# Attention steps of a macaron block: variance roots on GpSimd, normalisation on ScalarE, experts from sorted maxima

## What was changed

VectorE keeps the statistics and aggregates them to mean and variance with one instruction for each tile. GpSimd takes the root (a power of -0.5 and one Newton step) and the bias -mean times root; ScalarE normalises with scale and bias, one instruction for each tile, ahead of its copy of the weighed values. In the second layer's routing the two best experts come from an instruction that sorts the eight largest values; ties are broken by a small addend. Places are reduced straight to whole numbers for both choices at once. The gathers are split two and two around the heads of keys and queries, and of a sequence's four scatters the last one is issued in the next step, behind the roots.

```diff
--- before.py
+++ after.py
@@ -94,11 +94,13 @@
         lg, lg2, eq = (sb(n, [P, W[0], E]) for n in ("lg", "lg2", "eq"))
         one = sb("one", [P, TOPK, NT, E])
         both = sb("both", [P, 2, W[0], E], F16)
+        tie_part, largest, order = sb("tie_part", [P, E]), sb("largest", [P, W[1], 8]), sb("order", [P, W[1], 8])
         m1, m2, pick, den = (sb(n, [P, W[0]]) for n in ("m1", "m2", "pick", "den"))
         edelta, e2 = sb("edelta", [P, 2, W[0]]), sb("e2", [P, 2, W[0]])
         tag = sb("tag", [P, TOPK, NT, 2])
         gate = tag[:, :, :, 1]
         places = sb("places", [P, W[0], E])
+        mine = sb("mine", [P, TOPK, W[1], E])
         taken = sb("taken", [P, E])
         slot = sb("slot", [P, TOPK, NT])
         slot_i = sb("slot_i", [P, TOPK, NT], I32)
@@ -122,7 +124,12 @@
         xg = sb("xg", [P, 2, SH, DW])
         meta = sb("meta", [P, TILES, SH, 2])
         y_row = sb("y_row", [P, 2, SH], I32)
-        held, idle, warm = sb("held", [P, 1]), sb("idle", [P, 1]), sb("warm", [P, 1])
+        warm = sb("warm", [P, 1])
+        mv = sb("mv", [P, 2 * NT_B, 2])
+        v_eps, v_half, v_root, v_sq, v_newton, v_rstd, m_less, m_bias = (
+            sb(n, [P, 2 * NT_B]) for n in ("v_eps", "v_half", "v_root", "v_sq", "v_newton", "v_rstd", "m_less", "m_bias"))
+        c_eps, c_root, c_half, c_less, c_three = (
+            sb(n, [P, 2 * NT_B]) for n in ("c_eps", "c_root", "c_half", "c_less", "c_three"))
         gh, gl = sb("gh", [P, 2, SLOT_T], F16), sb("gl", [P, 2, SLOT_T], F16)
         rh, rl = sb("rh", [P, 2, HC, SLOT_T], F16), sb("rl", [P, 2, HC, SLOT_T], F16)
 
@@ -232,7 +239,9 @@
         z_full, rh_done, rl0_done, rl1_done = (sem(n) for n in ("z_full", "rh_done", "rl0_done", "rl1_done"))
         y_full, y_done = sem("y_full"), sem("y_done")
         fetched, add_chain, added = [sem(f"fetched{u}") for u in range(YG)], sem("add_chain"), sem("added")
-        tagged, centred = sem("tagged"), sem("centred")
+        tagged, one_done = sem("tagged"), sem("one_done")
+        stats_done, aggr_done, root_chain, rstd_done = (
+            sem(n) for n in ("stats_done", "aggr_done", "root_chain", "rstd_done"))
         fetched_last = [sem(f"fetched_last{u}") for u in range(LAST_U)]
         out_stored = sem("out_stored")
         masks_chain, taken_done, wT_full, wT_done, masks_done = (
@@ -255,8 +264,9 @@
 
         MG_LINKS = 5
         LN_LINKS = 1 + 7 + 3 + 3 * NEWTON
-        ROUTE_LINKS = 12
-        PLACE_LINKS = 6
+        ROOT_LINKS = 8
+        ROUTE_LINKS, SORT_LINKS = 12, 4
+        PLACE_LINKS, SLOT_LINKS = 6, 3
         GATE_LINKS = 3
         SNAP_LINKS = 3
         TABLE_LINKS = 13
@@ -489,9 +499,11 @@
             nc.gpsimd.memset(strip16[:, :, :], 0.0).then_inc(masks_chain, 1)
             nc.gpsimd.memset(headrow[:, :], 1.0).then_inc(masks_chain, 1)
             nc.gpsimd.memset(ones[:, :], 1.0).then_inc(masks_chain, 1)
+            for a, v in ((c_eps, EPS), (c_root, -0.5), (c_half, -0.5), (c_less, -1.0), (c_three, 1.5)):
+                nc.gpsimd.memset(a[:, :], v).then_inc(masks_chain, 1)
             nc.gpsimd.memset(maskb[:, :, :], 0.0).then_inc(masks_chain, 1)
-            n[0] = 8
-            pool.wait_ge(masks_chain, 8)
+            n[0] = 13
+            pool.wait_ge(masks_chain, 13)
             s16 = strip16[:, :, :].rearrange("p g h -> p (g h)")
             for j in range(HP):
                 sj = slice(QB * j, QB * (j + 1))
@@ -530,7 +542,9 @@
             def attention_step(i, odd, fetch, project, middle, finish, route):
 
                 if project or route:
-                    norms(i, par(i, odd), project, route)
+                    roots(i, project, route)
+                if 0 <= i - 3:
+                    scatter(1, i - 3, 1 - par(i, odd), 3, 4)
                 if finish:
                     pool.wait_ge(ob_done, i)
                     nc.gpsimd.tensor_tensor(ahead[:, :], o_sb[:, S0_AT:S0_AT + NM], o_sb[:, MT_AT:MT_AT + NM],
@@ -545,6 +559,8 @@
                         mxd[:, :, :, :],
                         mx[:, :, :].rearrange("p g q -> p q g")[:, :, :, None].broadcast_to([P, NQ, HG, HP]),
                         strip[:, None, None, :].broadcast_to([P, NQ, HG, HP]), ALU.mult).then_inc(mxd_done, 1)
+                if 0 < i + 3 < B:
+                    gather(i + 3, 0)
                 if project:
                     u = 1 - par(i, odd)
                     pool.wait_ge(qk_done, 6 * (i + 1) + 6)
@@ -553,9 +569,9 @@
                     nc.gpsimd.tensor_tensor(q0[:, u, :, :], qrow[:, u, :, 0:1].broadcast_to([P, HG, NH]),
                                             strip16[:, :, :], ALU.mult).then_inc(bd_done, 1)
                 if 0 < i + 3 < B:
-                    gather(i + 3)
+                    gather(i + 3, 1)
                 if route:
-                    scatter(1, i - 2, par(i, odd))
+                    scatter(1, i - 2, par(i, odd), 0, 3)
 
             def merge(b, u):
 
@@ -590,57 +606,62 @@
                 settle()
                 nc.gpsimd.tensor_tensor(att[:, :, :], att[:, :, :], t2[:, :, :], ALU.add).then_inc(att_done, 1)
 
-            def norms(i, u, project, route):
-
-                b, m = i + 1, i - 2
-                if project:
-                    if not (isinstance(b, int) and b == 0):
-                        pool.wait_ge(aT_full, b)
-                if route:
-                    pool.wait_ge(scattered[u], scattered_by(m, u))
-                pool.wait_ge(ln_chain, (i + 4) * LN_LINKS)
-                nc.gpsimd.tensor_tensor(held[:, :], ones[:, :], ones[:, :], ALU.mult)
-                a = u * W[1]
-                parts = [(axn[:, :, :], b, 0, aln_done)] * project
-                parts += [(xn[:, a:a + NT_B, 0, 0:D - 1], m, NT_B, ln_done)] * route
-
-                def wide(v, at, n):
-                    return v[:, at:at + NT_B, None].broadcast_to([P, NT_B, n])
-
-                for out, n, at, _ in parts:
-                    last = nc.gpsimd.tensor_tensor(out, xres[:, bass.ds(n * NT_B, NT_B), 0:out.shape[2]],
-                                                   wide(mean, at, out.shape[2]), ALU.subtract)
-                last.then_inc(centred, 1)
-                pool.wait_ge(centred, i + 2)
-                for out, _, at, done in parts:
-                    nc.gpsimd.tensor_tensor(out, out, wide(rstd, at, out.shape[2]), ALU.mult).then_inc(done, 1)
-
-            def scatter(ffn, m, u):
+            def roots(i, project, route):
+
+                k = [(i + 1) * ROOT_LINKS]
+                at = slice(0 if project else NT_B, 2 * NT_B if route else NT_B)
+
+                def link(ins):
+                    ins.then_inc(root_chain, 1)
+                    k[0] = k[0] + 1
+
+                def settle():
+                    pool.wait_ge(root_chain, k[0])
+
+                def to(out, a, b, op):
+                    return nc.gpsimd.tensor_tensor(out[:, at], a[:, at], b[:, at], op)
+
+                pool.wait_ge(aggr_done, i + 2)
+                link(to(v_eps, mv[:, :, 1], c_eps, ALU.add))
+                link(to(m_less, mv[:, :, 0], c_less, ALU.mult))
+                settle()
+                link(to(v_root, v_eps, c_root, ALU.pow))
+                link(to(v_half, v_eps, c_half, ALU.mult))
+                settle()
+                link(to(v_sq, v_root, v_root, ALU.mult))
+                settle()
+                link(to(v_newton, v_sq, v_half, ALU.mult))
+                settle()
+                link(to(v_newton, v_newton, c_three, ALU.add))
+                settle()
+                link(to(v_rstd, v_root, v_newton, ALU.mult))
+                settle()
+                to(m_bias, m_less, v_rstd, ALU.mult).then_inc(rstd_done, 1)
+
+            def scatter(ffn, m, u, first, end):
 
                 if ffn == 0:
                     pool.wait_ge(ln_done, m + 1)
                     pool.wait_ge(slot_done, m + 1)
                 else:
                     pool.wait_ge(tagged, m + 1)
-                for t in range(W[ffn]):
-                    for k in range(TOPK):
-                        to, width = rows_in(ffn)
-                        n = m * W[ffn] + t
-                        pool.indirect_dma_start(
-                            to, bass.IndirectOffsetOnAxis(ap=slot_i[:, k, n:n + 1], axis=0),
-                            row_of(ffn, m, u, t, k)[:, 0:width], None
-                        ).then_inc(scattered[u] if ffn else group_scattered[m], 16)
-
-            def gather(m):
+                for t, k in [(t, k) for t in range(W[ffn]) for k in range(TOPK)][first:end]:
+                    to, width = rows_in(ffn)
+                    n = m * W[ffn] + t
+                    pool.indirect_dma_start(
+                        to, bass.IndirectOffsetOnAxis(ap=slot_i[:, k, n:n + 1], axis=0),
+                        row_of(ffn, m, u, t, k)[:, 0:width], None
+                    ).then_inc(scattered[u] if ffn else group_scattered[m], 16)
+
+            def gather(m, k):
 
                 u = m % YG
```

(88 more changed lines are left out.)

## What the kernel has to compute

```python
x = x + 0.5 * moe(layernorm(x))
x = x + attention(layernorm(x))      # 16 heads of 8; window of +-16, token 0 global both ways
x = x + 0.5 * moe(layernorm(x))

def layernorm(x): return (x - mean(x)) / sqrt(var(x) + 1e-5)
def moe(x):       # 8 experts, the best 2 of each token, hidden size 512
    logits = x @ Wr + br
    top_vals, top_idx = top_k(logits, 2)
    gate = softmax(logits, -inf outside top_idx)
    y = relu(x @ W1 + b1) @ W2 + b2          # for each expert
    return sum(y * gate, over experts)
```

## The kernel as it stood

| | before |
|---|---|
| time, median of 3 | 771.81 us |
| profiled execution, its span | 775.47 us, 773.7 us |
| VectorE (DVE) busy | 607.6 us (79%) |
| TensorE (PE) busy, mean granted clock | 560.2 us (72%), 0.907 |
| GpSimd (POOL) busy | 426.0 us (55%) |
| ScalarE (ACT) busy | 307.8 us (40%) |
| one step, 402 to 423 us: DVE, PE, POOL, ACT busy | 19.68, 17.11, 14.28, 10.79 us |

### Profiler output for the unedited kernel

How to read it: one execution, slowest core, us unless ns; L and a number is a source line. 1 busy time by engine, 2 the same in 40 slices (tenths; PEclk the granted TensorE clock), 3 DMA queues, 4 the chain that set the end, 5 groups by cost and what they waited for, 6 DMA issues and landing times.

```text
span 773.7 us, 25821 instructions
## 1 busy us (share of the span) xinstructions
PE 560.2 (72%) x9796; PEld 471.8 (61%) x9812; DVE 607.6 (79%) x1920; ACT 307.8 (40%) x755; POOL 426.0 (55%) x642
## 2 busy tenths in 40 slices
PE   0264089999955788788888878887863699999910
PEld 0263078899943566566666666675653488888810
DVE  6966977777735889999999899999975687777734
ACT  1131134455422445555444444455521245555500
POOL 8667878800123346666667667664455255665520
PEclk9999999999986899999999799998966599999965
DMA  8611135323310000000011111100000243333257
GB/s 232 218 44 50 58 104 165 105 83 90 85 54 20 26 16 23 22 27 27 24 30 30 30 31 30 30 26 13 10 22 22 56 120 103 85 85 85 71 146 200
DMA packets 66461, 52.20 MB, mean 67 GB/s; under 512 B 7493, under 2 KB 58949, under 8 KB 66343
## 3 DMA queue, kind: packets, MB, share of 16 engines
q1 hardware_dynamic: 57704, 32.78, 15.5%
q0 software_dynamic: 8640, 17.78, 7.3%
HBM read 27.38 MB, written 23.15 MB: 65 GB/s over the span
## 4 chain that ended last, share of the span: by engine, by line
PE 44%; DVE 38%; POOL 5%; issue 5%; DMA 3%; ACT 2%; SPq 1%; POOLq 0%; DVEq 0%
PE psum L1546 5%; PE psum L1568 5%; PE psum L1569 4%; PE psum L1567 4%; PE psum L1548 4%; PE psum L1547 4%; DVE w1f L1007 4%; DVE mx L959 3%; DVE w1f L965 3%; PE psum L1457 2%; DVE krow L982 2%; PE psum L1476 2%; PE psum L1535 2%; PE psum L1511 2%; DVE qrow L982 2%
## 5 line engine op out<-in xcount | busy, mean ns | idle before, releaser
L1198 DVE SCALAR_TENSOR_TENSOR rl<-psum,rh 128x512 f16<-128x512 f32 x156 | 104.7, 690 | 42.8 <-ACT rh L836 41.4
L1568 PE MATMUL psum<-w2l,rh 128*128 x624 | 115.7, 219 | 0.0
L1569 PE MATMUL psum<-w2h,rl 128*128 x624 | 115.7, 219 | 0.0
L836 ACT ACTIVATE rh<-psum 128x512 f16<-128x512 f32 x156 | 93.2, 597 | 51.3 <-PE psum L1548 46.9
L1567 PE MATMUL psum<-w2h,rh 128*128 x624 | 113.5, 219 | 0.0
L688 POOL DMA_INDIRECT result_rows<-ysb,y_row x78 | 74.7, 958 | 54.0 <-DVE ysb L1215 41.5
L1546 PE MATMUL psum<-gh,w1h 128*128 128x256 f16 x312 | 87.2, 279 | 14.8 <-DVE gl L1193 13.1
L1548 PE MATMUL psum<-gh,w1l 128*128 128x256 f16 x312 | 86.8, 278 | 0.0
L1547 PE MATMUL psum<-gl,w1h 128*128 128x256 f16 x312 | 86.8, 278 | 0.0
L629 POOL DMA_INDIRECT dispatch_rows<-xn,slot_i x64 | 62.7, 980 | 43.6 <-ACT xn L822 25.6
L629 POOL DMA_INDIRECT first_rows<-xn,slot_i x64 | 71.0, 1110 | 24.1 <-issue 18.6
(11 more groups left out here) (243 smaller groups left out, 1468.3 us busy)
## 6 DMA issues: line engine op xcount, KB each, us to landing
xg<-dispatch_rows SPq DMA_DIRECT2D x39, 130.0 KB
xg<-first_rows SPq DMA_DIRECT2D x39, 128.0 KB
expert_rows<-ysb SPq DMA_DIRECT2D x39, 128.0 KB, 1.9
xn<-result_rows SPq DMA_DIRECT2D x32, 128.0 KB, 2.8
xres<-in_L_attn_x_dram SPq DMA_DIRECT2D x4, 512.0 KB, 6.3
w1f<-in_L_ffn_W_dram SPq DMA_DIRECT2D x1, 2048.0 KB, 8.6
w_last<-in_L_ffn_W_dram SPq DMA_DIRECT2D x1, 2048.0 KB, 14.6
out_dram<-xres SPq DMA_DIRECT2D x4, 512.0 KB, 3.5
```

The lines of the kernel that those rows point to most:

```text
L836: nc.scalar.activation(rh[:, u, 2 * h:2 * h + 2, :], z[2 * u + h].rearrange("p (j s) -> p j s", s=SLOT_T), ACT.Relu).then_inc(rh_done, 1)
L1198: nc.vector.scalar_tensor_tensor(out=rl[:, u, 2 * h:2 * h + 2, :].rearrange("p j s -> p (j s)"), in0=z[2 * u + h], scalar=0.0, in1=rh[:, u ...
L1568: nc.tensor.matmul(o, rh[:, u, j, a], wl, start=False, stop=False)
L1569: last = nc.tensor.matmul(o, rl[:, u, j, a], wh, start=False, stop=(j == HC - 1))
```

## Timing with the edit

New time over old: 0.9879, so faster.

The changed kernel takes 762.13 us (median of four, 760.41 to 768.34) against 772.33 us before on the same chip: a ratio of 0.9879, with a 95% interval of 0.9844 to 0.9913. The forecast was 752 us; the time lies within its range of 737 to 767, but the gain of 10.2 us is only about half of the 20 us that were forecast.

The account below looks back on a forecast made before the run. VectorE was taken to set the attention stage's pace. Steps shorter by 0.8 to 1.5 us over some 15 give 12 to 22 us, short end steps about 4: 16 to 26 off 771.8, predicting 752 us, range 737 to 767.

Parts of the forecast that it names:

- VectorE set the pace, and most of its saving would be waited away: Attention step of 21.0 us, VectorE busy 19.7: over 4 us less work there shortens a step by only 0.8 to 1.5.
- the path: Attention step: new roots wait behind three GpSimd scatters, then ScalarE normalises before its copy, from which the merge starts.
- the size of two terms: GpSimd's roots about 2.3 us (nine small operations, 0.25 us and a hand-over each); ScalarE's normalisation about 1.0 us.
- the prediction's sum (near 418.0): GpSimd's merge, begun at 418.82 before, starts near 418.0 after scatters, roots, normalisation and copy: 0.8 us earlier.
- the second term: ScalarE's normalisation ahead of its copy of the weighed values, put at about 1.0 us.
- the quicker choice is mostly waited away: VectorE's routing: sorted maxima save about 1.3 us, mostly lost because the global row's maximum must wait for TensorE's scores.
- the better end of the range: A step 1.5 us shorter: without GpSimd's own normalisation the merge could start near 417.3, after TensorE's weighing and ScalarE's copy.
- some 15 full steps: Number of full attention steps over which 0.8 to 1.5 us each was to give 12 to 22 us.
- 4 for both ends: Short steps at both ends, where roots, choice and normalisation are a bare chain: about 4 us more gained.
- The feared way to the other side: GpSimd's power takes several us, delaying normalisation, copy and merge: with 3 us more, some 790 us; slower had chance 0.09.

## Looking back

### Why the prediction was right in its direction and wrong in its size

**The main cause.** The change gained only 10.2 us (772.33 to 762.13) because the roots, put on GpSimd behind three indirect transfers, became part of a serial chain that now sets the step: tags of the chosen experts, three scatters of 1.3 us, 3.06 us of roots on GpSimd, 1.65 us of normalisation and then a copy on ScalarE, the merge, and from the merge through ScalarE's exponentials and TensorE's projection to the next tags. VectorE's freed time became a wait of 3.27 us in a step for the merge's sums. That this chain sets the step was shown by shortening it: without the 1.04 us power in the roots (0.20 us in its place) the step fell from 20.31 to 19.46 us and the kernel to 747.08 us. With the roots put back on VectorE and all else changed the kernel took 750.49 us.

The gain that is left needs both halves of the change. With the old choice of experts and the old places put back and all else kept, the kernel took 776.66 us against 773.88 before the change, slightly slower. With the new choice alone on the kernel before, it took 767.95 us against 773.62, a gain of 5.7 us.

**Right: VectorE set the pace, and most of its saving would be waited away.** The prediction let a step lose 0.8 to 1.5 us of the 4 us that it took off VectorE. The step fell by 0.67 us, from 20.98 to 20.31, at TensorE's full clock. VectorE's lead was small: before the change the merge's sums were ready at 420.42 us and VectorE came for them at 420.79.

**Right: the path.** The prediction named roots behind three scatters, then the normalisation, then the copy and the merge. The trace of the changed kernel shows just this order.

**Wrong: the size of two terms.** The prediction put nine small operations of the roots at 2.3 us; they took 3.06, of which the power alone is 1.04 us, where 0.25 was assumed. The other eight with their hand-overs took the rest, about 2.0, as the prediction had them, and with a product in the power's place the whole chain took 2.20. So the error was the power, which no row of the kernel before priced. It put four normalising instructions at 1.0 us; they took 1.65. The merge's start is measured here from the end of the keys on VectorE, 421.84 us after the change and 405.54 before, which this line gives:

```profile
403.77 1.77 DVE L982 SCALAR_TENSOR_TENSOR krow<-hi_k,neg_k,psum 128x288 f16<-128x288 f16 x4
```

By the prediction's sum (near 418.0) the merge was to start 12.5 us after the keys, against 13.28 before the change. With the two excesses, 0.76 and 0.65 us, it would start after 13.9 us, later than before; with the old choice put back it did start after 13.91. The sorted choice, which the prediction held to be waited away, took 0.97 back, and in the changed kernel the merge started after 12.94 us (434.78). That is 0.34 us earlier than before the change; the other part of the 0.67 us is that VectorE, now waiting, starts the reciprocal 1.61 us after the merge's start instead of 1.97.

On the second term the Trainium skill's page "ScalarE: Activation LUTs", section "What ACT_TABLE_LOAD costs", gives an instruction 186 ns, 93 ns for each pointer operand and 0.833 ns an element, with 93 ns of overlap between neighbours; for scale and bias by pointer and 128 elements an estimate by that page is 479 ns for one and 1.64 us for four. The trace agrees: 486 ns for one in the median, 1.65 us for the four.

**Wrong: the step "the quicker choice is mostly waited away".** It was argued from VectorE's wait for TensorE's global row. In the changed kernel that wait is only 0.35 us at full clock, and the tags stand behind it, hence the scatters, hence the roots. Putting the old choice back lengthened the step from 20.31 to 21.28 us. Its worth depends on what stands around it: on the kernel before, alone, it gave 0.45 us a step at full clock, since there GpSimd's queue of eight transfers and the old normalisation was a second limit just under VectorE's, and VectorE then waited 0.66 us for the merge's sums.

**Wrong: the better end of the range.** A step shorter by 1.5 us needs a merge that starts as soon as TensorE has weighed; roots and normalisation stand before it in any case. The prediction also counted some 15 full steps; of the 15 distances between reciprocals before the change three, at the ends, were shorter (17.74 to 19.73 us). TensorE's clock took a little more. In the profiled execution before the change two steps were about 0.9 us longer than the usual one; in the one after, three were longer by 2.3, 1.2 and 1.2 us, and in the first of these, from 372 to 375 us, the granted clock was 0.50 (1.2 GHz) and the projection of the queries took 3.78 us where at 2.4 GHz it took 1.99. TensorE had waited 1.81 us for the normalised rows and 0.93 us for their turned copy just before; in a step whose projection ran at 2.4 GHz (from 414.70 us) these waits were 1.09 and 0.93. Before the change a stretch at 0.51 (378 to 381 us) left its step at 20.98 us, hidden behind VectorE's work. From the first reciprocal of the merge to the last the profiled executions differ by 6.5 us (310.2 against 303.7), where the prediction had 12 to 22; ahead of the first they differ by 4.0 and behind the last by 4.5, where it had 4 for both ends. The executions that the profiler took lie 15 us apart, more than the medians' 10.2.

**The feared way to the other side did not come.** The prediction feared a power of several us on GpSimd, and a slower kernel; it took 1.04 us, and taking it out made a step 0.85 us shorter.

**How much of the loss was the place of the roots.** With the roots put back on VectorE, behind the aggregation, and everything else changed, the kernel took 750.49 us and a step 19.66 us: VectorE had the bias 2.7 us after the aggregation; in the changed kernel GpSimd needed 3.06 us and began 1.1 us after the aggregation, behind the third scatter. With two scatters behind the roots instead of one, the roots kept on GpSimd, it took 751.86 us and a step 19.64 us. So the order of the transfers alone, which decides whether the roots wait behind the third scatter, is worth 0.67 us a step, as much as the whole change gained in one. What the normalisation on ScalarE and the split gathers are worth, each by itself, no run shows.

The Trainium skill's page "GPSIMD Engine Reference", section 4.1 "Engine selection", sends elementwise work to VectorE rather than to GpSimd. The traces agree here in the direction: an operation on 128x4 elements took 0.20 us on GpSimd and 0.16 to 0.17 on VectorE, and the whole root was faster on VectorE with three Newton steps (2.7 us) than on GpSimd with the power and one (3.06 us).

### What to carry to other kernels

Work taken off the busiest engine helps only as far as the next chain is shorter: before moving it, follow the chain through its new place, with everything that stands ahead of it in that engine's order, to the instruction that the busy engine then waits for. In these traces GpSimd took one indirect transfer every 1.3 us; where a short chain that others wait for is put into such a queue, put it ahead of the transfers that nobody waits for. And price an operation that no row shows by a wide range, or measure it alone first.

### What was not expected of the hardware

- GpSimd's power on 128x4 elements took 1.04 us in the median (0.72 at the least, over 128x4 and 128x2), five times an addition or product of the same size (0.20 us).
- ScalarE's normalisation of 128x128 elements with a scale and a bias for each partition took 486 ns, more than its copy of 128x352 from PSUM (0.43 us). One normalising instruction on 128x256 took 0.60 us where two on 128x128 took 0.88 together.
- On VectorE four aggregations together took 0.38 us, two sorts of eight maxima 0.23 to 0.24 us.
